# Powers of h and x1 read from VectorE's PSUM bank by the quantising multiplication, grid factors moved to GpSimd

## The edit

The grid factors of x1 and h are computed by GpSimd instead of VectorE (those of the weights stay on VectorE). VectorE copies each power, as 32-bit words that hold a pair of bfloat16 values, from SBUF to a part of its PSUM bank, and the quantising multiplication reads the power there. The order of all instruction lists is new; of that, three parts are shown: GpSimd at h of chunk 0, and VectorE at x1 of chunk 1 and at h of chunk 2. The order of TensorE, ScalarE and the DMA queue changes in many places in the same way, by a few steps each, and some attention tiles use the other one of two PSUM banks.

```diff
+        x_pow_ps = vbank[:, 168:168 + TILES * XB]
+        h_pow_ps = vbank[:, 360:360 + TILES * HB].rearrange("p (t g) -> p t g", t=TILES)
...
+            def grid_factor(inv, pow2, done):
+                nc.gpsimd.tensor_scalar(inv.bitcast(U16), pow2.bitcast(U16)[:, :, 0], -1.0, float(TO_GRID),
+                                        ALU.mult, ALU.add).then_inc(done, 1)
+
+            def x_factor(ts):
+                blocks = slice(ts.start * XB, ts.stop * XB)
+                grid_factor(x_inv[:, blocks], x_pow[:, blocks, :], s_xinv)
+
+            def h_factor(n, t):
+                grid_factor(h_inv[:, t], h_pow[:, t], s_hinv)
...
             q_times_kvsum(1, 0)
+            pool.wait_ge(s_kvsum, 4)
+            q_times_kvsum(1, 1)
+            pool.wait_ge(s_hexp, 1)
+            h_factor(0, 0)
             pool.wait_ge(s_hinv, 1)
             round_h(0, 0)
-            q_times_kvsum(1, 1)
+            pool.wait_ge(s_hexp, 2)
+            h_factor(0, 1)
             pool.wait_ge(s_hinv, 2)
             round_h(0, 1)
+            pool.wait_ge(s_hexp, 3)
+            h_factor(0, 2)
+            pool.wait_ge(s_hq, 1)
             pool.wait_ge(s_hinv, 3)
             round_h(0, 2)
             pool.wait_ge(s_ve1, 2)
             rstd_1(ALL)
             pool.wait_ge(s_rs1, 2)
             shift_1(ALL)
+            h_factor(0, 3)
             pool.wait_ge(s_hinv, 4)
             round_h(0, 3)
...
+            def words_to_pairs(words):
+                return words.bitcast(BF16).rearrange("p (g o) -> p g o", o=2)
...
-            def x_factor(ts):
-                blocks = slice(ts.start * XB, ts.stop * XB)
-                grid_factor(x_inv[:, blocks], x_pow[:, blocks, :], s_xinv)
 
             def quantise_x(ts):
-                times_power(xq[:, ts].rearrange("p t c -> p (t c)"), x_round[:, ts.start * C:ts.stop * C], x_pow[:, ts.start * XB:ts.stop * XB, :],
+                times_power(xq[:, ts].rearrange("p t c -> p (t c)"), x_round[:, ts.start * C:ts.stop * C],
+                            words_to_pairs(x_pow_ps[:, ts.start * XB:ts.stop * XB]),
                             (ts.stop - ts.start) * XB).then_inc(s_xq, 1)
 
...
-            def h_factor(n, t):
-                grid_factor(h_inv[:, t], h_pow[:, t], s_hinv)
 
             def quantise_h(n, t):
-                times_power(hq[:, t], h_round[:, t % 2], h_pow[:, t], HB).then_inc(s_hq, 1)
+                times_power(hq[:, t], h_round[:, t % 2], words_to_pairs(h_pow_ps[:, t]), HB).then_inc(s_hq, 1)
+
+            def copy_x_power(ts):
+                blocks = slice(ts.start * XB, ts.stop * XB)
+                nc.vector.tensor_copy(x_pow_ps[:, blocks].bitcast(U32), x_pow[:, blocks, :].rearrange("p g o -> p (g o)").bitcast(U32)).then_inc(s_xpow, 1)
+
+            def copy_h_power(n, t):
+                nc.vector.tensor_copy(h_pow_ps[:, t].bitcast(U32), h_pow[:, t].rearrange("p g o -> p (g o)").bitcast(U32)).then_inc(s_hpow, 1)
 
             def residual_2(n, t):
...
             dve.wait_ge(s_x1, 2)
             x_max(1, ALL)
+            dve.wait_ge(s_xamax, 2)
+            x_power(ALL)
+            dve.wait_ge(s_xexp, 2)
+            copy_x_power(ALL)
+            dve.wait_ge(s_down, 2)
+            residual_2(0, 1)
             dve.wait_ge(s_hround, 4)
             quantise_h(0, 3)
-            dve.wait_ge(s_xamax, 2)
-            x_power(ALL)
-            dve.wait_ge(s_down, 2)
-            residual_2(0, 1)
-            dve.wait_ge(s_xexp, 2)
-            x_factor(ALL)
             dve.wait_ge(s_z[1], 6)
             feature(2, 1, 1, abank[1])
+            dve.wait_ge(s_xpow, 2)
+            dve.wait_ge(s_xround, 2)
+            quantise_x(ALL)
+            dve.wait_ge(s_down, 3)
+            residual_2(0, 2)
+            dve.wait_ge(s_z[0], 6)
+            feature(2, 0, 1, abank[0])
             dve.wait_ge(s_f[1], 6)
             sum_k(2, 1)
-            dve.wait_ge(s_down, 3)
...
             dve.wait_ge(s_h, 18)
             h_max(2, 0)
-            dve.wait_ge(s_recb, 7)
-            dve.wait_ge(s_num, 7)
-            attention_out(3, 0)
             dve.wait_ge(s_hamax, 9)
             h_power(2, 0)
-            aggregate_2(ALL)
+            dve.wait_ge(s_num, 7)
+            dve.wait_ge(s_recb, 7)
+            attention_out(3, 0)
+            dve.wait_ge(s_hexp, 9)
+            copy_h_power(2, 0)
             dve.wait_ge(s_h, 20)
             h_max(2, 1)
-            dve.wait_ge(s_hexp, 9)
-            h_factor(2, 0)
+            dve.wait_ge(s_hamax, 10)
+            h_power(2, 1)
+            aggregate_2(ALL)
             dve.wait_ge(s_recb, 8)
             dve.wait_ge(s_num, 8)
             attention_out(3, 1)
             dve.wait_ge(s_h, 22)
             h_max(2, 2)
-            dve.wait_ge(s_hamax, 10)
-            h_power(2, 1)
+            dve.wait_ge(s_mv2, 2)
+            mean_var_2(ALL)
+            dve.wait_ge(s_hround, 9)
+            quantise_h(2, 0)
             dve.wait_ge(s_hamax, 11)
             h_power(2, 2)
-            dve.wait_ge(s_hexp, 10)
-            h_factor(2, 1)
-            mean_var_2(ALL)
-            dve.wait_ge(s_hexp, 11)
-            h_factor(2, 2)
-            dve.wait_ge(s_hround, 9)
-            quantise_h(2, 0)
+            copy_h_power(2, 1)
             dve.wait_ge(s_h, 24)
             h_max(2, 3)
+            dve.wait_ge(s_hpow, 10)
+            dve.wait_ge(s_hround, 10)
+            quantise_h(2, 1)
+            copy_h_power(2, 2)
```

More of the change, by code:

```diff
@@ L465, in _ @@
             q_times_kvsum(2, 1)
+            pool.wait_ge(s_hexp, 5)
+            h_factor(1, 0)
+            pool.wait_ge(s_hinv, 5)
+            round_h(1, 0)
             pool.wait_ge(s_ve2, 1)
             rstd_2(ALL)
+            pool.wait_ge(s_hexp, 6)
+            h_factor(1, 1)
             pool.wait_ge(s_rs2, 1)
             shift_2(ALL)
-            pool.wait_ge(s_hinv, 5)
-            round_h(1, 0)
             pool.wait_ge(s_hinv, 6)
             round_h(1, 1)
+            pool.wait_ge(s_hexp, 7)
+            h_factor(1, 2)
             pool.wait_ge(s_hinv, 7)
             round_h(1, 2)
+            pool.wait_ge(s_hexp, 8)
+            h_factor(1, 3)
+            pool.wait_ge(s_hinv, 8)
+            round_h(1, 3)
             pool.wait_ge(s_ve1, 3)
@@ L491, in _ @@
             round_h(2, 0)
+            pool.wait_ge(s_hexp, 10)
+            h_factor(2, 1)
+            pool.wait_ge(s_hinv, 10)
+            round_h(2, 1)
             pool.wait_ge(s_ve2, 2)
             rstd_2(ALL)
+            pool.wait_ge(s_hexp, 11)
+            h_factor(2, 2)
             pool.wait_ge(s_rs2, 2)
             shift_2(ALL)
-            round_h(2, 1)
+            pool.wait_ge(s_hexp, 12)
+            h_factor(2, 3)
+            pool.wait_ge(s_hinv, 11)
+            round_h(2, 2)
             pool.wait_ge(s_ve1, 4)
@@ L513, in _ @@
             round_h(3, 0)
+            pool.wait_ge(s_kvsum, 10)
             q_times_kvsum(4, 1)
+            pool.wait_ge(s_hexp, 14)
+            h_factor(3, 1)
+            pool.wait_ge(s_ve2, 3)
+            rstd_2(ALL)
             pool.wait_ge(s_hinv, 14)
             round_h(3, 1)
-            pool.wait_ge(s_ve2, 3)
-            rstd_2(ALL)
             pool.wait_ge(s_rs2, 3)
             shift_2(ALL)
+            pool.wait_ge(s_hexp, 15)
+            h_factor(3, 2)
+            pool.wait_ge(s_hexp, 16)
+            h_factor(3, 3)
             pool.wait_ge(s_hinv, 15)
@@ L536, in _ @@
             q_times_kvsum(5, 0)
+            pool.wait_ge(s_kvsum, 12)
+            q_times_kvsum(5, 1)
+            pool.wait_ge(s_hexp, 17)
+            h_factor(4, 0)
+            pool.wait_ge(s_ve2, 4)
+            rstd_2(ALL)
             pool.wait_ge(s_hinv, 17)
             round_h(4, 0)
-            q_times_kvsum(5, 1)
+            pool.wait_ge(s_hexp, 18)
+            h_factor(4, 1)
+            pool.wait_ge(s_rs2, 4)
+            shift_2(ALL)
             pool.wait_ge(s_hinv, 18)
             round_h(4, 1)
[L542 to L545, removed]
+            pool.wait_ge(s_hexp, 19)
+            h_factor(4, 2)
             pool.wait_ge(s_hinv, 19)
@@ L551, in _ @@
             shift_1(ALL)
+            pool.wait_ge(s_hexp, 20)
+            h_factor(4, 3)
+            pool.wait_ge(s_hq, 18)
+            pool.wait_ge(s_hinv, 20)
             round_h(4, 3)
-            pool.wait_ge(s_f[0], 13)
-            q_times_ksum(6, 0)
+            pool.wait_ge(s_xexp, 6)
+            x_factor(ALL)
             pool.wait_ge(s_xinv, 6)
             round_x(5, ALL)
+            pool.wait_ge(s_ksum, 13)
+            q_times_ksum(6, 0)
             pool.wait_ge(s_ksum, 14)
@@ L562, in _ @@
             q_times_kvsum(6, 1)
+            pool.wait_ge(s_hexp, 21)
+            h_factor(5, 0)
             pool.wait_ge(s_hinv, 21)
             round_h(5, 0)
+            pool.wait_ge(s_hexp, 22)
+            h_factor(5, 1)
             pool.wait_ge(s_hinv, 22)
@@ L576, in _ @@
             shift_1(ALL)
+            h_factor(5, 3)
```

(214 more changed lines are left out.)

844 lines of the change are left out of this document (368 added, 476 removed).

## What the kernel has to compute

```python
def block_quant(v, m_bits, bk):
    *lead, K = v.shape
    vb = v.reshape(*lead, K // bk, bk)
    amax = jnp.max(jnp.abs(vb), axis=-1, keepdims=True)
    e = jnp.floor(jnp.log2(jnp.maximum(amax, tiny)))
    scale = jnp.exp2(e - m_bits)
    return (jnp.round(vb / scale) * scale).reshape(v.shape)

qkv = einsum('btc,ec->bte', x, Wqkv) + bqkv          # then q, k, v in 16 heads
q, k = elu(q * scale) + 1, elu(k * scale) + 1
y = q * cumsum(k * v) / clip(sum(q * cumsum(k)), 1e-3)
x1 = layernorm(x + y @ Wproj.T + bproj)
h = gelu(block_quant(x1) @ block_quant(w_fc).T + b_fc)
out = layernorm(x1 + block_quant(h) @ block_quant(w_proj).T + b_proj)
```

## Where the time went without the edit

| | |
|---|---|
| time, median of 3 runs | 273.74 us (271.97 to 273.95) |
| time of the profiled execution | 271.2 us |
| span of the profile | 269.1 us |
| busy TensorE / VectorE | 240.1 us (89%) / 236.2 us (88%) |
| busy ScalarE / GpSimd | 159.2 us (59%) / 153.3 us (57%) |
| share of the chain that ended last | VectorE 47%, TensorE 31%, ScalarE 7%, DMA 5%, GpSimd 5% |

### One profiled run, no edit

How to read it: one execution, slowest core, us unless ns; L and a number is a source line. 1 busy time by engine, 2 the same in 40 slices (tenths; PEclk the granted TensorE clock), 3 DMA queues, 4 the chain that set the end, 5 groups by cost and what they waited for, 6 DMA issues and landing times.

```text
span 269.1 us, 3439 instructions
## 1 busy us (share of the span) xinstructions
PE 240.1 (89%) x1204; PEld 144.5 (54%) x1204; DVE 236.2 (88%) x497; ACT 159.2 (59%) x262; POOL 153.3 (57%) x118
## 2 busy tenths in 40 slices
PE   7999789999999997999999999998799999939770
PEld 7446644764576456565647556654466545624350
DVE  1399798889999998989979998999999999996962
ACT  2652437784478564886538754784369645635633
POOL 1064366666548562669745771567338864963871
PEclk9999999999999999999979997999999999997997
DMA  5940200025212732025902452055401640264022
GB/s 151 362 113 2 78 1 0 4 86 109 54 26 39 203 70 41 2 39 130 164 20 39 117 145 52 14 115 146 80 0 31 163 77 4 40 156 41 0 78 78
DMA packets 49473, 20.68 MB, mean 77 GB/s; under 512 B 38961, under 2 KB 49201, under 8 KB 49457
## 3 DMA queue, kind: packets, MB, share of 16 engines
q1 hardware_dynamic: 47824, 20.20, 32.4%
q10 hardware_dynamic: 1632, 0.27, 0.6%
HBM read 7.35 MB, written 4.19 MB: 43 GB/s over the span
## 4 chain that ended last, share of the span: by engine, by line
DVE 47%; PE 31%; ACT 7%; DMA 5%; POOL 5%; issue 2%; SPq 0%; ACTq 0%; POOLq 0%; DVEq 0%
DVE vbank L1136 9%; PE hbank L2063 7%; DVE hq L1149 6%; PE bbank L2034 5%; PE abank L2012 5%; DVE ksum L1177 5%; PE hbank L2061 4%; DVE vbank L1197 4%; PE bbank L2019 3%; DVE kf L1170 3%; DVE qf L1170 2%; PE dbank L2073 2%; DMA Wqkv_sb<-in_L_attn_Wqkv_dram 2%; DVE r L1252 2%; DVE h_inv L1144 2%
## 5 line engine op out<-in xcount | busy, mean ns | idle before, releaser
L2012 PE MATMUL abank<-xT,WqkvT 128*128 128x512 f32 x176 | 82.6, 600 | 4.2 <-DVE qf L1170 2.0
L408 POOL TENSOR_TENSOR h_round<-h,h_inv 128x1024 f16<-128x1024 f32 x32 | 64.6, 2019 | 34.3 <-DVE h_inv L1144 33.7
L668 ACT ACTIVATE h<-hbank 128x512 f32<-128x512 f32 x64 | 37.7, 599 | 29.7 <-PE hbank L2063 29.0
L2012 PEld LDWEIGHTS abank<-xT,WqkvT 128*128 128x128 f32 x176 | 31.4, 192 | 33.8 <-issue 24.6
L1136 DVE TENSOR_REDUCE vbank<-h 128x32 f32<-128x1024 f32 (+1 forms) x34 | 43.2, 1280 | 3.1 <-ACT h L668 3.0
L2063 PE MATMUL hbank<-w_fcT,xqT 128*128 128x512 bf16 x128 | 40.2, 397 | 0.0
L661 ACT ACTIVATE expz<-abank,zbias_neg 128x512 f32<-128x512 f32 x30 | 20.6, 687 | 27.2 <-PE abank L2012 27.2
L2073 PE MATMUL dbank<-w_prT,hT 128*128 128x256 bf16 x256 | 34.1, 277 | 1.5 <-ACT hT L700 1.0
L2073 PEld LDWEIGHTS dbank<-w_prT,hT 128*128 128x128 bf16 x256 | 24.9, 99 | 12.9 <-issue 6.8
L2034 PE MATMUL bbank<-WprojT,y 128*128 128x256 f32 x128 | 31.7, 380 | 0.0
L384 POOL TENSOR_TENSOR num<-qf,kvsum 128x512 f32<-128x512 f32 x16 | 20.3, 1274 | 17.1 <-DVE kvsum L1182 17.1
(11 more groups left out here) (105 smaller groups left out, 368.7 us busy)
## 6 DMA issues: line engine op xcount, KB each, us to landing
x_sb<-in_L_attn_x_dram SPq DMA_DIRECT2D x8, 512.0 KB, 4.0
out_dram<-o_sb SPq DMA_DIRECT2D x7, 512.0 KB, 3.2
h<-in_L_ffn_w_fc_dram SPq DMA_DIRECT2D x1, 1024.0 KB, 9.7
h<-in_L_ffn_w_proj_dram SPq DMA_DIRECT2D x1, 1024.0 KB, 11.0
Wqkv_sb<-in_L_attn_Wqkv_dram SPq DMA_DIRECT2D x3, 256.0 KB, 6.3
out_dram<-o_sb SPq DMA_DIRECT2D x4, 128.0 KB, 1.7
hT<-hq SPq DMA_TRANSPOSE x28, 3.1
Wproj_sb<-in_L_attn_Wproj_dram ACTq DMA_DIRECT2D x1, 256.0 KB, 7.2
```

Of the source, the lines that this page charges most:

```text
L408: nc.gpsimd.tensor_tensor(h_round[:, t % 2].rearrange("p (g j) -> p g j", j=BLOCK_K), h[:, t].rearrange("p (g j) -> p g j", j=BLOCK_K), h_ ...
L668: nc.scalar.activation(h[:, t, half * HALF:(half + 1) * HALF], hbank[half][:, :], ACT.Gelu).then_inc(s_h, 1)
L2012: last = nc.tensor.matmul(ps[:, :], WqkvT[:, k, e * P:(e + 1) * P], xT[:, k], start=(k == 0), stop=(k == CC - 1))
```

## Expected

The prediction took VectorE to bound the kernel's middle, with TensorE close behind. Stalls of 6.5 and 4.8 us, together 11.3, were counted at 60%, 7 us, from 273.7 to 266.5 us; range 259 to 278.

## Measured

Faster: a run takes 4.4% less time than it did.

The kernel after the change takes 261.07 us (median of 4 runs, 259.58 to 261.67), beside 272.86 us before (271.35 to 273.95): a ratio of 0.956, 95% interval 0.949 to 0.964. The span of the profile is 257.5 us, where it was 269.1. Medians in this document are of all runs of a kernel, while ratios leave out disturbed runs (longer, most of them at a lower granted clock), so the two can differ: of the four runs of the kernel with both parts in the old order (259.60, 262.60, 263.68 and 264.25 us) the ratio counts the first two, and the one profiled run of the kernel with the factor's move alone in the old order was a disturbed one (275.28 us at a granted clock of 0.956).

A forecast was written before the change was run, and what follows sets the result against it.

The forecast's parts named there:

- the stall and its release: VectorE's quantising multiplication and grid factor sometimes wait for GpSimd over shared memory; ending this removes 6.5 and 4.8 us.
- one rounding as the measure of the longest wait: On VectorE, the longest instructions' excess, about 1.6 to 1.7 us, was put near one GpSimd rounding multiplication.
- the price of a factor on GpSimd: Each grid factor adds some 0.24 us to GpSimd, about 8 us in all, mostly in its idle time.
- the rival: VectorE's multiplication loses its double rate with a bank input: 17 us paid against 11.3 saved, about 280 us; slower, chance 0.22.
- the conversion: Share of VectorE's saving that reaches the kernel's end: 60%, 7 us, since TensorE follows closely.
- VectorE's 11.3 us: Stall removed from VectorE over 32 executions each: 6.5 us in the quantising multiplication plus 4.8 us in the grid factor.
- the sum: VectorE's reckoned saving: 6.5 plus 4.8 us, together 11.3, with the copy replacing the factor's 175 ns counted as nil.

## Looking back

### Why the prediction was right in direction and short in size

**The cause.** The kernel got 4.4% faster because two VectorE instructions no longer wait for GpSimd: the quantising multiplication, which had both its inputs in SBUF, and the grid factor, which GpSimd now makes itself. Before, the multiplication's 32 executions on h had a median of 684 ns, a mean of 886 and a longest of 2283, and the eight that took over 0.8 us each ended 0.55 us after a GpSimd multiplication that was under way when they started; after, the longest is 689. In the kernel after the change, putting the read of the power back to SBUF took the time from 261.07 to 276.55 us, and putting the factor back on VectorE took it to 274.54 us. In the old order of the lists the power in the bank alone saved 2.4% (263.97 us) and both parts together 4.2%, so the multiplication's read is not the whole of it.

**Right: the stall and its release.** The prediction read the gap between mean and median as waiting for GpSimd, 6.5 us in the multiplication and 4.8 us in the grid factor. It took one rounding as the measure of the longest wait; half of the eight long multiplications waited for one of GpSimd's multiplications of the attention instead. Both stalls went, to 680 ns for the multiplication and a copy of 183 ns in place of the factor's 326. That the copy costs about what the factor's own 175 ns cost held as well, as did the price of a factor on GpSimd (218 ns; 0.24 us was reckoned).

**Right: the rival did not come about.** The strongest way to slower was that with an input in the bank the multiplication would lose its double rate and take about 1217 ns, for a time near 280 us. It took 680 ns. The Trainium skill, "VectorE: DVE Perf Modes", section "The perf-mode tier table", lists multiplications of two tensors at the single rate when an operand is in PSUM. Here 1024 values of 2 bytes in neighbouring pairs, one input from SBUF and one from PSUM, took 680 ns, and the block maximum over as many values 1218 ns; the measurement decides.

**Wrong in size: the conversion.** The term that was mis-sized is the share of VectorE's 11.3 us that reaches the end: 60% was counted, 7 us (by which 273.7 gives 266.7, not the 266.5 that was written), since TensorE follows closely. The time fell by 11.8 us. VectorE's busy time fell by more than was counted, by 14.5 us, of which the 11.8 are 81%; in the kernel with both parts in the old order it fell by 12.0 us and the span of the profile by 11.5, nearly all of it. TensorE was busy 89% of the span before, but part of its idle time was waiting for VectorE: 15.9 us before, 4.3 after, and 9.9 with both parts in the old order. That these waits shrank does not add up to the gain by itself, as some went over to others: TensorE's waits of all kinds fell from 22.2 to 17.2 us, and those for DMA rose from 1.3 to 6.3. So TensorE, nearly as busy as VectorE, held back less of the gain than was counted. The rate is no constant. In the kernel after the change, putting the power's read back to SBUF raised VectorE's busy time by 16.0 us and the kernel's by 15.5, and putting the factor back on VectorE raised them by 11.4 and 13.5; but moving the factor to GpSimd alone, in the old order, took 11.5 us off VectorE's busy time and only 0.5% off the kernel's. Why so little reached the end there stays open.

**Left out of the sum.** VectorE's busy time fell by 14.5 us, not 11.3. The multiplications of x1 (5.6 to 4.8 us), their factors (2.2 us, now copies of 1.6) and a scaling of the weights' powers near the start (2.3 to 0.4 us) make up the rest. The last comes with the new order: with both parts in the old order the scaling still took 2.3 us. GpSimd's own stalls, 3.7 us in the rounding of h alone, weren't counted either: a rounding that started 0.17 us behind a multiplication took 2.28 us instead of 1.90, so a collision costs whichever engine comes second. About 1 us of the gain may come with the higher granted clock, 0.988 against 0.975 in the profiles: an estimate from the runs of before, which took about 1.5 us less at 0.984 than at 0.969. That the clock is the cause of that difference isn't shown.

**Not foreseen: what the order does.** The prediction gave the new order no term. It is not neutral: alone, without the bank and with the factor on VectorE, it took 287.55 us, 5.5% slower than before, since the multiplication's stalls then cost more (mean 1035 ns, before 886) and so do the factor's (498 ns, before 326). With both mechanisms in place no difference between the orders is shown: 0.956 of the time before (0.949 to 0.964), and 0.958 with the old order (0.947 to 0.970). So no gain of the new order is shown, and its loss goes when the stalls go. What the factor's move adds to the bank in the old order, 0.976 against 0.958, isn't settled, as the two intervals (0.969 to 0.983, 0.947 to 0.970) touch; alone it gave 0.5%. In the new order it is: with the bank in place, the factor on VectorE costs 13.5 us.

### What to carry to other kernels

- Where VectorE and GpSimd both work on SBUF, compare mean and median of each VectorE instruction, and look for a longest one that exceeds the median by a GpSimd instruction. Here that gap was stall, and for an instruction with two inputs it was removed by giving VectorE one of them from its PSUM bank, where a copy of 183 ns put it.
- Do not discount a gain on the limiting engine only because another engine is as busy: look first at what that other engine's idle time waits for. Here 60% was counted, and 81% of VectorE's saved time reached the end.
- An order that does no harm in a kernel without collisions can cost more than the old one when it is used without the cure (here 5.5%); judge a mechanism in the old order too.

### What the runs showed of the hardware that was not expected

- A multiplication with one 2-byte input from PSUM and one from SBUF runs as fast as with both from SBUF: 677 against 684 ns median for 1024 values.
- A VectorE instruction with one small tensor input can stall as long as the multiplication does: the grid factor, 32 values of 2 bytes, took up to 1880 ns before at a median of 175, and up to 1559 ns with the factor put back on VectorE in the kernel after. There 13 of the 32 took over 0.2 us, and each of these ended 0.04 or 0.05 us after a GpSimd multiplication; a held multiplication of 1024 values ended 0.55 us after one. The copy of 32 words of 4 bytes into the bank had a mean of 182 ns in that kernel, while the factor averaged 440.
- The time and the mean granted TensorE clock go together only loosely from run to run of the same kernel: runs of the kernel before at a mean clock of 0.984 took 268.91 to 270.89 us, those at 0.969 took 271.21 to 271.41, about 1.5 us more on average, but two at 0.976 took 269.04 and 269.07.
